# Last layer norm read straight from the product's PSUM banks, by halves of the pair

**Trace summary.** One profiled execution on the slowest core, in us unless ns is written; L12 is line 12 of the kernel. 1 busy time (PEld: TensorE's weight loads), 2 busy tenths in 40 slices (PEclk: granted clock), 3 DMA queues, 4 the chain that ended last, 5 costly groups with the idle time before them and its releaser, 6 DMA issues. The chain is left out here.

```text
span 1267.0 us, 25939 instructions
## 1 busy us (share of the span) xinstructions
PE 1204.1 (95%) x8400; PEld 748.2 (59%) x8400; DVE 1044.8 (82%) x2865; ACT 1035.0 (82%) x2200; POOL 370.7 (29%) x434
## 2 busy tenths in 40 slices
PE   7998899999999999999999999999999999998685
PEld 4355556666665756666565656666565666655562
DVE  4665889889898988889898888979888897988665
ACT  5876698888979798998989899898989889796455
POOL 4122333233223323322332232232233233223140
PEclk9998999999999999999999999999999999999697
DMA  7210201212030121203012121202112120110101
GB/s 247 65 44 1 76 25 51 84 51 83 0 118 15 50 83 50 83 12 121 0 50 82 50 83 32 100 0 73 59 50 83 50 83 0 61 39 18 50 1 66
DMA packets 65505, 72.52 MB, mean 57 GB/s; under 512 B 5827, under 2 KB 38595, under 8 KB 65466
## 3 DMA queue, kind: packets, MB, share of 16 engines
q1 hardware_dynamic: 63882, 72.02, 17.3%
q10 hardware_dynamic: 1584, 0.01, 0.1%
HBM read 55.24 MB, written 16.78 MB: 57 GB/s over the span
## 5 line engine op out<-in xcount | busy, mean ns | idle before, releaser
L601 PE MATMUL bank<-xT_hi,w_hi 128*128 128x512 f16 x768 | 292.7, 381 | 4.8 <-DVE cand L1702 2.2
L602 PE MATMUL bank<-xT_lo,w_hi 128*128 128x512 f16 x768 | 291.9, 380 | 0.0
L603 PE MATMUL bank<-xT_hi,w_lo 128*128 128x512 f16 x768 | 291.8, 380 | 0.0
L2263 POOL TENSOR_SCALAR_AFFINE_SELECT dec<-dec 128x256 f32<-128x256 f32 x256 | 110.2, 454 | 515.6 <-ACT dec L1244 515.5
L1811 DVE SCALAR_TENSOR_TENSOR wts<-bank,dec 128x384 f32<-128x384 f32 x256 | 132.1, 548 | 48.1 <-PE bank L713 25.0
L1242 ACT ACTIVATE dec<-bank,a_tok 128x256 f32<-128x256 f32 x256 | 121.7, 475 | 52.3 <-PE bank L697 52.3
L2279 POOL TENSOR_TENSOR hn<-hn,normw_bc 128x1024 f32<-128x1024 f32 x31 | 73.5, 2371 | 238.2 <-DVE hn L1864 238.2
L603 PEld LDWEIGHTS bank<-xT_hi,w_lo 128*128 128x128 f16 x768 | 75.2, 98 | 91.4 <-issue 1.1
L1184 ACT ACTIVATE soft<-soft 128x512 f32<-128x512 f32 x192 | 118.9, 627 | 7.8 <-DVE soft L1684 3.7
L601 PEld LDWEIGHTS bank<-xT_hi,w_hi 128*128 128x128 f16 x768 | 80.6, 105 | 71.4 <-DVE splus L1705 7.6
L2252 POOL TENSOR_TENSOR fgate<-splus 128x512 f32<-128x512 f32 x64 | 81.7, 1276 | 105.3 <-DVE splus L1705 105.3
(11 more groups left out here) (188 smaller groups left out, 2857.7 us busy)
## 6 DMA issues: line engine op xcount, KB each, us to landing
x_in<-in_x_dram SPq DMA_DIRECT2D x16, 1024.0 KB, 6.6
x_res<-in_x_dram SPq DMA_DIRECT2D x16, 1024.0 KB, 7.3
ctx_v<-in_ctx_dram SPq DMA_DIRECT2D x64, 256.0 KB, 3.2
out_dram<-y SPq DMA_DIRECT2D x15, 1024.0 KB, 6.0
x<-in_L_attn_W_f_dram SPq DMA_DIRECT2D x1, 1024.0 KB, 5.9
y<-in_L_attn_W_i_dram SPq DMA_DIRECT2D x1, 1024.0 KB, 11.1
hid<-in_L_attn_W_h_dram SPq DMA_DIRECT2D x1, 1024.0 KB, 13.7
y<-in_L_ffn_W_dram SPq DMA_DIRECT2D x1, 1024.0 KB, 13.2
```

The source lines that it names most:

```text
L601: pe.matmul(to[:, :], hi, xT_hi[:, part, :], start=(part == 0), stop=False)
L602: pe.matmul(to[:, :], hi, xT_lo[:, part, :], start=False, stop=False)
L603: mm = pe.matmul(to[:, :], lo, xT_hi[:, part, :], start=False, stop=(part == CH - 1))
L2263: last = G.affine_select(out=diag, in_=diag, compare_op=ALU.is_ge, fill=0.0, base=0, pattern=[[0, 2], [1, P]], channel_multiplier=-1)
```

**Timings so far.**

| what | value |
|---|---|
| median of three runs | 1269.47 us |
| profiled execution | 1269.25 us, span 1267.0 us |
| TensorE (PE) busy | 1204.1 us, 95% |
| VectorE (DVE) busy | 1044.8 us, 82% |
| ScalarE (ACT) busy | 1035.0 us, 82% |
| GpSimd (POOL) busy | 370.7 us, 29% |
| mean granted clock of TensorE | 0.979 |

**Task.**

```python
x = layernorm(x + minlstm(x, W_f, b_f, W_i, b_i, W_h, b_h))        # gated recurrence, a scan along the sequence
x = layernorm(x + mlstm_attention(x, ctx, ctx, igate, fgate, norm_w))  # 8 heads, decay matrix, head norm
W_eff = W + up_aux @ (lora_up @ (lora_down @ down_aux))
x = layernorm(x @ W_eff.T + b)                                     # the last product and the last norm
# layernorm(x) = (x - mean) / sqrt(var + 1e-5), without weights
```

**Change tried.** The copy and its semaphore go. The statistics read the bank, the norm is done for the two tiles of a half at a time, and its last activation reads the bank and writes SBUF. What waited for the copy waits for that activation. In the loop, the order of the work on TensorE, ScalarE, VectorE and, in one place, GpSimd is new, and so is the order of the transposes' two banks; the special end is changed only where it held the copy and the norm.

```diff
-ACT_F_STEPS = 4
+ACT_F_STEPS = 5
 # TensorE, b_values (first head of a half)
-                        pe.wait_ge(y3_done, q * TILES - TILES // 2 + b * (TILES // 2))
+                        pe.wait_ge(out_ready, q * TILES - TILES // 2 + b * (TILES // 2))
 # TensorE, f_last (tiles 2 and 3)
-                        pe.wait_ge(y3_done, q * TILES + (t - 1))
+                        pe.wait_ge(out_ready, q * TILES + (t - 1))
 # ScalarE
-            def f_take(q, t):
-                if t == 0 and (not isinstance(q, int) or q > 0):
-                    act.wait_ge(stored, q * 16)
-                act.wait_ge(ffn_full, q * TILES + (t + 1))
-                nc.scalar.activation(y3[:, t, :], Z[t % 2][:, :], ACT.Copy).then_inc(y3_done, 1)
-            def f_out(q, b=None):
-                act.wait_ge(shift3_ready, q + 1 + (b or 0))
+            def f_out(q, b):
+                if b == 0 and (not isinstance(q, int) or q > 0):
+                    act.wait_ge(stored, q * 16)
+                act.wait_ge(shift3_ready, q * PAIR + (b + 1))
                 for t in tiles_of(b):
-                    nc.scalar.activation(y3[:, t, :], y3[:, t, :], ACT.Identity, bias=shift3[:, t:t + 1],
+                    nc.scalar.activation(y3[:, t, :], Z[t % 2][:, :], ACT.Identity, bias=shift3[:, t:t + 1],
                                          scale=rstd3[:, t:t + 1]).then_inc(out_ready, 1)
 # VectorE
-            def f_out_stats(q, t, steps, apart=False):
-                dve.wait_ge(y3_done, q * TILES + (t + 1))
-                steps.mark(V.bn_stats(stats3[:, t, :], y3[:, t, :]))
-                tiles = tiles_of(t // HALVES if apart else None)
+            def f_out_stats(q, t, steps):
+                dve.wait_ge(ffn_full, q * TILES + (t + 1))
+                steps.mark(V.bn_stats(stats3[:, t, :], Z[t % 2][:, :]))
+                tiles = tiles_of(t // HALVES)
...
 # the loop's order on TensorE, from the last product's tile 1 to the first values
                 if f:
                     f_last(q - 1, 1, 2, xb)
-                b_spread_max(q, 0, 2)
-                b_scores(q, 0, 1, xb)
-                if f:
                     f_last(q - 1, 1, 3, xb)
                 if a:
                     a_product(q + 1, 3, 2, 0, xb)
+                b_scores(q, 0, 1, xb)
+                if a:
                     a_product(q + 1, 3, 2, 1, xb)
+                    a_product(q + 1, 3, 2, 2, xb)
                 b_scores(q, 0, 2, xb)
-                b_values(q, 0, 0, xb)
+                if a:
+                    a_product(q + 1, 3, 2, 3, xb)
                 b_spread_max(q, 0, 3)
                 if turn:
                     a_turn_x(q + 2, 0, xb)
                     a_turn_x(q + 2, 1, xb)
+                b_values(q, 0, 0, xb)
                 b_values(q, 0, 1, xb)
...
 # the special end, ScalarE, last pair
-                f_take(q, 0)
-                f_take(q, 1)
                 f_rstd3(q, steps_e, 0)
-                f_take(q, 2)
                 f_out(q, 0)
-                f_take(q, 3)
                 f_rstd3(q, steps_e, 1)
                 f_out(q, 1)
```

More of the change, by code:

```diff
@@ L886, in step @@
                 b_turn_ctx(q, 0, xb)
+                if a:
+                    a_product(q + 1, 1, 1, 1, xb)
+                    a_product(q + 1, 1, 1, 2, xb)
                 b_turn_ctx(q, 1, xb)
                 if a:
-                    a_product(q + 1, 1, 1, 1, xb)
                     a_product(q + 1, 1, 2, 2, xb)
@@ L893, in step @@
                     a_product(q + 1, 1, 2, 3, xb)
+                    a_product(q + 1, 1, 1, 3, xb)
                 b_turn_ctx(q, 3, xb)
                 if a:
-                    a_product(q + 1, 1, 1, 2, xb)
+                    a_product(q + 1, 2, 0, 0, xb)
                 b_turn_x1(q, 0, xb)
                 if a:
[L899 to L902, removed]
                     a_product(q + 1, 2, 0, 1, xb)
@@ L905, in step @@
                     a_product(q + 1, 2, 0, 3, xb)
+                b_turn_x1(q, 1, xb)
                 b_gates_ctx(q, xb)
@@ L916, in step @@
                 if a:
-                    a_product(q + 1, 3, 0, 0, xb)
+                    a_product(q + 1, 2, 2, 0, xb)
+                    a_product(q + 1, 2, 2, 1, xb)
                 b_turn_gates(q)
                 if a:
-                    a_product(q + 1, 2, 2, 0, xb)
-                    a_product(q + 1, 2, 2, 1, xb)
                     a_product(q + 1, 2, 2, 2, xb)
[L923 to L928, removed]
                     a_product(q + 1, 2, 2, 3, xb)
+                    a_product(q + 1, 3, 0, 0, xb)
                 if f:
@@ L938, in step @@
                 if a:
-                    a_product(q + 1, 3, 1, 0, xb)
-                    a_product(q + 1, 3, 1, 1, xb)
-                    a_product(q + 1, 3, 0, 3, xb)
+                    a_product(q + 1, 3, 0, 1, xb)
+                b_cumulate(q)
+                if a:
+                    a_product(q + 1, 3, 0, 2, xb)
                 if f:
@@ L945, in step @@
                     prep_last(2)
-                b_max_back(q)
+                b_rows(q)
+                if a:
+                    a_product(q + 1, 3, 1, 0, xb)
                 if f:
@@ L951, in step @@
                 if a:
+                    a_product(q + 1, 3, 1, 1, xb)
+                b_max_back(q)
+                if a:
                     a_product(q + 1, 3, 1, 2, xb)
+                    a_product(q + 1, 3, 1, 3, xb)
                 b_spread_max(q, 0, 0)
                 if a:
-                    a_product(q + 1, 3, 1, 3, xb)
+                    a_product(q + 1, 3, 0, 3, xb)
                 b_scores(q, 0, 0, xb)
@@ L965, in step @@
                     f_last(q - 1, 1, 1, xb)
+                b_spread_max(q, 0, 2)
+                if f:
                     f_last(q - 1, 1, 2, xb)
-                b_spread_max(q, 0, 2)
-                b_scores(q, 0, 1, xb)
-                if f:
                     f_last(q - 1, 1, 3, xb)
@@ L982, in step @@
                 b_values(q, 0, 3, xb)
+                if turn:
+                    a_product(q + 2, 0, 0, 0, xb)
                 b_scores(q, 0, 3, xb)
-                if a:
-                    a_product(q + 1, 3, 2, 2, xb)
-                    a_product(q + 1, 3, 2, 3, xb)
                 b_spread_max(q, 1, 0)
                 if turn:
-                    a_turn_x(q + 2, 2, xb)
+                    a_product(q + 2, 0, 1, 0, xb)
                 b_values(q, 0, 4, xb)
-                if turn:
-                    a_turn_x(q + 2, 3, xb)
                 b_values(q, 0, 5, xb)
@@ L995, in step @@
                 if turn:
-                    a_product(q + 2, 0, 0, 0, xb)
+                    a_turn_x(q + 2, 2, xb)
                 b_values(q, 0, 7, xb)
                 if turn:
+                    a_turn_x(q + 2, 3, xb)
                     a_product(q + 2, 0, 0, 1, xb)
-                b_scores(q, 1, 0, xb)
                 b_spread_max(q, 1, 1)
@@ L1005, in step @@
                     f_last(q - 1, 2, 2, xb)
-                b_spread_max(q, 1, 2)
-                if f:
                     f_last(q - 1, 2, 3, xb)
                     f_last(q - 1, 3, 0, xb)
-                b_scores(q, 1, 1, xb)
+                    f_last(q - 1, 3, 1, xb)
+                    f_last(q - 1, 3, 2, xb)
+                b_spread_max(q, 1, 2)
+                b_scores(q, 1, 0, xb)
+                if f:
+                    f_last(q - 1, 3, 3, xb)
                 if turn:
                     a_product(q + 2, 0, 0, 2, xb)
-                if f:
-                    f_last(q - 1, 3, 1, xb)
+                    a_product(q + 2, 0, 2, 0, xb)
@@ L1015, in step @@
+                b_scores(q, 1, 1, xb)
+                b_spread_max(q, 1, 3)
                 if turn:
-                    a_product(q + 2, 0, 2, 0, xb)
+                    a_product(q + 2, 0, 2, 1, xb)
                 if a:
                     a_turn_hidden(q + 1, 0, xb)
[L1019 to L1022, removed]
                 if turn:
-                    a_product(q + 2, 0, 1, 0, xb)
@@ L1025, in step @@
-                b_scores(q, 1, 2, xb)
+                    a_product(q + 2, 0, 1, 1, xb)
+                if a:
+                    a_turn_hidden(q + 1, 1, xb)
                 if turn:
                     a_product(q + 2, 0, 0, 3, xb)
-                    a_product(q + 2, 0, 1, 1, xb)
+                    a_product(q + 2, 0, 2, 2, xb)
+                b_scores(q, 1, 2, xb)
                 b_values(q, 1, 0, xb)
-                if a:
-                    a_turn_hidden(q + 1, 1, xb)
-                b_values(q, 1, 1, xb)
@@ L1033, in step @@
                 if turn:
                     a_product(q + 2, 0, 1, 2, xb)
+                    a_product(q + 2, 0, 2, 3, xb)
+                b_values(q, 1, 1, xb)
+                if a:
+                    a_turn_hidden(q + 1, 2, xb)
                 b_values(q, 1, 2, xb)
                 if a:
-                    a_turn_hidden(q + 1, 2, xb)
```

(168 more changed lines are left out.)

42 lines of the change are left out of this document (9 added, 33 removed), and 2 rows, old and new, of the table X_ORDER.

**Forecast.** TensorE was taken to bound the loop, busy 398.63 of 400 us. The loop's gain and loss cancel to 0 and the tail adds about 3 us: 1272.5 us, range 1261 to 1286 us.

**After the run.** The kernel now needs 4.4% more time.

The changed kernel took 1325.96 us, median of four runs (1324.33 to 1328.35), against 1269.16 us before: 1.0445 times as long, with a 95% interval of 1.0424 to 1.0466. It is slower by 56.8 us.

A forecast was written before the change was run, and what follows sets the result against it.

The forecast's parts named there:

- the two holds of the pair before: In the end, the pair before the last: holding its Z banks longer costs about 1 us more in total.
- The one wait it sized in full: In the last pair, tile 2 waits for tile 0's output where it waited for a copy: about 3 us more.
- the sum of waits: In the end: about 3 us for tile 2, about 1 us for the pair before, less 0.60 us copy; about 3 us.
- nearly fits: In the loop: banks stay held about 4 us from a half's last product, with an estimated 5 us of work behind it.
- no pauses to win back: In the loop: products follow one another every 0.22 us, so the rows show no hidden pauses to recover.
- a gain of 0 to 0.3 us a round and a loss of 0 to 0.5 us: In the loop, per pair: less idle time and switching against TensorE pauses from delayed VectorE or ScalarE steps; likeliest they cancel.
- the order's switching: In the loop: the new order can gain only the little idle time and switching left, 0 to 0.3 us a pair.
- the saved copies: On ScalarE: four copies of 0.60 us in each of 16 pairs go, about 38 us, off the path.

**Why the prediction was wrong.**

The kernel was forecast at 1272.5 us with a range of 1261 to 1286 us, as a loop that changes nothing and an end about 3 us longer. It took 1325.96 us, 56.8 us more than before. Two causes stand behind most of that. The longer hold of the two PSUM banks Z, which the last product shares with the attention's values, costs 24.0 us in the special end, the part behind the loop. The new order of the work costs 26.1 us over 13 rounds of the loop in the trace; the largest item there that runs could show is a collision between VectorE and GpSimd, 11.1 us.

**The end: right mechanism, wrong size.** A pair of sequences is four tiles, and the end works off the last two pairs. The forecast had tile 2 of the last pair wait 3 us for the output activation that frees its bank, and gave 1 us to the two holds of the pair before, less 0.6 us for the copy that is saved: 3.4 us, taken as about 3. The one wait it sized in full measured 3.06 us. The two holds of the pair before measured 3.01 and 3.54 us: the end has no work to put into them either. That makes 9.6 us. Most of the rest goes with the clock: the granted clock was 1.00 where the kernel before computed these values and scores, and 0.50 to 0.51, the lower level of 1.2 GHz, in much of the same stretch of the changed kernel, where a product of 512 columns followed the last at 0.43 us instead of 0.22 us. From 1252.1 to 1265.8 and from 1276.0 to 1287.5 us TensorE ran matmuls nearly back to back at that level; half of these 25.2 us, 12.6 us, is what the clock took there, worked out and not isolated by a run. With only the end's copies put back the kernel took 1301.94 us, 24.0 us less, and the end went from 94.6 to 70.4 us with the mean clock back at 0.88. What the loop hands over is not the cause: the changed end has 6.8 us at the lower clock ahead of its first pause, and in a kernel with the copies put back there, and two VectorE steps of the loop moved, the end has the same 6.8 us and takes 71.7 us. The step that failed is the sum of waits: it gave 1 us to two holds that measured 6.55 us, and nothing to the lower clock behind the pauses.

**The loop: the hold was not the matter, the order was.** The forecast said that the hold "nearly fits" behind the products the order puts there. It fits: TensorE shows no wait for the output activation in the loop, where that activation ends 4.5 and 5.5 us behind the last product of a half and the first values start 4.9 and 6.5 us behind it. (The forecast had taken about 4 us for the hold and an estimated 5 us for the work behind it.) It also said that the rows show no pauses to win back, which held. What failed is the step that gave the new order a gain of 0 to 0.3 us a round and a loss of 0 to 0.5 us, and let them cancel. A round went from 73.09 to 75.14 us, 26.1 us over 13 rounds: TensorE waits 9.5 us for a gate and 8.4 us for a low split, both from VectorE, and is itself busy 6.3 us longer with the same matmuls. The new order starts a two-column VectorE operation, the shift of the second norm, while GpSimd multiplies the normed heads, and the shift then lasts until GpSimd's 2.37 us operation ends: 1.34 us instead of 0.15 us, with the gate that TensorE waits for behind it. With that one line moved ahead of the head norm the changed kernel took 1314.90 us, 11.1 us less. With that one line moved into the collision the kernel before took 1293.35 us, 24.6 us more, all else as it was.

The Trainium skill states this in "SBUF — State Buffer", section "Who interferes with whom": a VectorE instruction with two inputs in SBUF contends with a GpSimd instruction that reads SBUF, and whichever comes second is blocked until the first has finished. The traces here agree: the shift ends within 0.02 us of GpSimd's operation, and no shift is longer than 0.16 us in the kernel that has it ahead of the head norm.

**What stays open in the loop.** With the shift moved a round still takes 74.4 us, 1.3 us more than before. In its trace TensorE waits 0.7 us a round for a low split (the low half of a float16 split, which frees a bank of transposes) behind the head norm, and is busy 73.3 us a round instead of 72.7 us with the same 518 matmuls at full clock. The forecast took the order's switching for a possible gain; the second figure is a loss that no run isolates. Moving the head norm behind that split as well sent the wait to the next split and cost 6.3 us instead of gaining 5 to 12 us. More collisions of VectorE and GpSimd are in that trace, 0.77 us a round for the caps of the gates and the head variances and 0.67 us for the scans, and none was undone by a run. The two cures that worked, the shift ahead of the head norm and the copies in the end, were not run together without a third change; the best of the kernels with the direct reading in the loop took 1298.17 us, 1.022 times the kernel before. Nor were the 4.0 us at the start and the 5.5 us in the last round taken apart; in the last round the mean granted clock was 0.75 instead of 0.82.

**ScalarE's relief.** The forecast put the saved copies, 38 us, off the path. That held: ScalarE is busy 25 us less, and no time came of it.

**What to carry to other kernels.**

A PSUM bank that is released by the last operation of a chain, not by a copy, needs work of that chain's length behind it; a loop may have it while its epilogue has none, so the epilogue can keep the copy. When the order of an engine's queue changes, the new overlaps have to be read too: a VectorE operation with two SBUF inputs that starts beside a GpSimd operation can last as long as what is left of GpSimd's, however small it is (0.15 us became 1.34 us here). The sign in a trace is one instruction far above the shortest of its own form, with its end at a fixed distance behind the end of a GpSimd operation.

**What the runs showed of the hardware.**

- A VectorE operation of 0.15 us lasted 1.34 us, 1.93 us and 1.94 us in three kernels, each time while GpSimd multiplied two tensors from SBUF for 2.35 to 2.37 us. VectorE operations with one input in PSUM ran beside the same GpSimd operations at their usual 0.68 and 0.74 us.
- Taken over nine rounds, the time that VectorE's instructions lay more than 0.1 us above the fastest tenth of their form was 0.0 us a round in the kernel before and 2.6 us in the changed one, of which the shift made 1.19 us and the scans 0.62 us. It counts as busy time, and no wait is shown for it. Over the whole kernel the shifts, the caps of the gates, the scans and the head variances are busy 19.2, 8.2, 8.2 and 4.7 us longer than before, 40.3 of the 44.2 us by which VectorE is busier.
- The scans, with a mean of 0.68 us before, took up to 0.83 us beside GpSimd's masks. They were held until a mask had ended, like the shift: from 250 to 1100 us in the changed kernel 55 scans took 0.77 to 0.82 us, and each ended 0.54 us behind the end of the mask that ran when it started; the other 37 had a mean of 0.67 us, and none of them ran beside a GpSimd operation.
- An operation with one tensor input in SBUF was held as well: one cap of a gate, 0.42 us, took 0.86 us in each of 12 rounds there, and each time it ended 0.28 us behind the end of GpSimd's 1.3 us operation beside it.
